# A graph attention layer: slots without a neighbour get an index beyond the table, and the gathers are bounded

## What was changed

Where a slot holds no neighbour its index is raised to 2^20, with one to two more VectorE operations ahead of `index`, and every gather has a bound, beyond which a row is passed over instead of fetched. As such a slot of SBUF is then not written, GpSimd clears `x_raw` ahead of H's gathers and three parts of the ring `kv` behind them (after `positions_made`, ahead of A's gathers). The declarations of the semaphores are left out here.

```diff
@@ -87,6 +87,7 @@
 BANKS_FILLED = [[i] for i in range(4)] + [g[u:u + 2] for g in GROUPS[1:TABLE_GROUPS] for u in (0, 2)] + [
     [32], [33, 34], [35, 36], [37, 38], [39, 40], [41, 42]]
 STAGES = 4
+FAR = 2.0 ** 20
 
 
 def with_query(i):
@@ -191,6 +192,9 @@
         spread_rest = sb("spread_rest", [P, MAX_CANDS * FOLDS], I32)
         found = [sb(f"found{t}", [P, 8 * r.rounds]) for t, r in enumerate(TILES)]
         index = sb("index", [P, SLOTS], U32)
+        found_either = sb("found_either", [P, SLOTS])
+        far_if_none = sb("far_if_none", [P, SLOTS])
+        far = sb("far", [P, 1])
         own_edges_sb = sb("own_edges_sb", [P, len(TILES)], I32)
         worst = sb("worst", [P, WORST])
         worst_of_row = sb("worst_of_row", [P, 1])
@@ -588,13 +597,17 @@
             def gather_tokens(j):
                 n = next(n for n, (first, last) in enumerate(RAW_GATHERS) if first <= j < last)
                 pool.indirect_dma_start(x_raw[:, j, :], None, table,
-                                        bass.IndirectOffsetOnAxis(ap=index[:, j:j + 1], axis=0)).then_inc(raw_in[n], 16)
+                                        bass.IndirectOffsetOnAxis(ap=index[:, j:j + 1], axis=0),
+                                        bounds_check=TABLE_ROWS - 1, oob_is_err=False).then_inc(raw_in[n], 16)
 
             def gather(n):
                 for j in range(*GATHERS[n]):
                     pool.indirect_dma_start(kv[:, j, :], None, kv_dram,
-                                            bass.IndirectOffsetOnAxis(ap=index[:, j:j + 1], axis=0)).then_inc(kv_in[n], 16)
-
+                                            bass.IndirectOffsetOnAxis(ap=index[:, j:j + 1], axis=0),
+                                            bounds_check=N - 1, oob_is_err=False).then_inc(kv_in[n], 16)
+
+            nc.gpsimd.memset(x_raw[:, 1:, :], 0.0).then_inc(raw_clear, 1)
+            pool.wait_ge(raw_clear, 1)
             pool.wait_ge(index_made, 1)
             for j in range(*TILES[H].near):
                 gather_tokens(j)
@@ -616,6 +629,10 @@
                                             pattern=[[PARTS, HEAVY]], channel_multiplier=-1).then_inc(const_step, 1)
                     pool.wait_ge(const_step, 8)
                     nc.gpsimd.memset(heavy_rows[0:FIRST_PARTS, 0:1], 1.0).then_inc(sums_made, 1)
+            pool.wait_ge(positions_made, 1)
+            for a, b in ((12, 24), (24, 36), (38, 49)):
+                nc.gpsimd.memset(kv[:, a:b, :], 0.0).then_inc(ring_clear, 1)
+            pool.wait_ge(ring_clear, 3)
             pool.wait_ge(index_made, 2)
             for q in range(TABLE_GROUPS):
                 pool.wait_ge(kv_stored[q], 64 if q == 0 else 16)
@@ -1134,6 +1151,7 @@
                                         ).then_inc(heavy_step_made, 1)
                 nc.vector.tensor_scalar(part_turn[:], part[:], 3, None, ALU.logical_shift_right
                                         ).then_inc(heavy_step_made, 1)
+                nc.vector.memset(far[:], FAR).then_inc(far_made, 1)
                 dve.wait_ge(heavy_step_made, 1)
                 nc.vector.tensor_tensor(part_first[:], first_row[:], part_fold[:], ALU.logical_shift_left
                                         ).then_inc(heavy_step_made, 1)
@@ -1181,9 +1199,23 @@
                 slots = TILES[t].slots
                 return found[t][:, 0:slots] if t in (H, A, C) else found[t][:, slots - 1::-1]
 
-            def rows_at(slots, found_a, found_b):
-                nc.vector.scalar_tensor_tensor(index[:, slice(*slots)], found_a, 0.0, found_b, ALU.max, ALU.max
-                                               ).then_inc(index_made, 1)
+            def rows_at(slots, found_a, found_b=None, least=0.0):
+
+                cols = slice(*slots)
+                count = rows_count[0] = rows_count[0] + 1
+                if found_b is not None:
+                    nc.vector.tensor_tensor(found_either[:, cols], found_a, found_b, ALU.max).then_inc(either_made, 1)
+                    either_count[0] += 1
+                    dve.wait_ge(either_made, either_count[0])
+                    found_a = found_either[:, cols]
+                dve.wait_ge(far_made, 1)
+                nc.vector.scalar_tensor_tensor(far_if_none[:, cols], found_a, least,
+                                               far[:].broadcast_to([P, slots[1] - slots[0]]), ALU.is_lt, ALU.mult
+                                               ).then_inc(far_if_none_made, 1)
+                dve.wait_ge(far_if_none_made, count)
+                nc.vector.tensor_tensor(index[:, cols], found_a, far_if_none[:, cols], ALU.max).then_inc(index_made, 1)
+
+            rows_count, either_count = [0], [0]
 
             def note_bias(t, least):
                 r = TILES[t]
@@ -1203,8 +1235,7 @@
                 dve.wait_ge(heavy_coded, 1)
                 find(H, heavy_codes, heavy_rest, 0.0)
                 dve.wait_ge(round_found, rounds_before(H + 1))
-                nc.vector.tensor_scalar(index[:, slice(*TILES[H].near)], in_slots(H), float(POSITIONS), None, ALU.max
-                                        ).then_inc(index_made, 1)
+                rows_at(TILES[H].near, in_slots(H), None, float(POSITIONS))
                 note_bias(H, float(POSITIONS))
                 nc.vector.tensor_scalar(worst[:, WORST_AT[H]:WORST_AT[H] + 1], found[H][:, TILES[H].slots:TILES[H].slots + 1],
                                         float(POSITIONS), None, ALU.subtract).then_inc(worst_noted, 1)
@@ -1231,18 +1262,18 @@
                 dve.wait_ge(round_found, rounds_before(t + 1))
                 if t == A:
                     n = SHARED_AB[0] - r.near[0]
-                    rows_at((r.near[0], SHARED_AB[0]), in_slots(A)[:, 0:n], in_slots(A)[:, 0:n])
+                    rows_at((r.near[0], SHARED_AB[0]), in_slots(A)[:, 0:n])
                 elif t == B:
                     n, m = SHARED_AB[0] - TILES[A].near[0], SHARED_AB[1] - SHARED_AB[0]
                     rows_at(SHARED_AB, in_slots(A)[:, n:], in_slots(B)[:, 0:m])
-                    rows_at((SHARED_AB[1], r.near[1]), in_slots(B)[:, m:], in_slots(B)[:, m:])
+                    rows_at((SHARED_AB[1], r.near[1]), in_slots(B)[:, m:])
                 elif t == C:
                     n = SHARED_CE[0] - r.near[0]
-                    rows_at((r.near[0], SHARED_CE[0]), in_slots(C)[:, 0:n], in_slots(C)[:, 0:n])
+                    rows_at((r.near[0], SHARED_CE[0]), in_slots(C)[:, 0:n])
                 else:
                     n, m = SHARED_CE[0] - TILES[C].near[0], SHARED_CE[1] - SHARED_CE[0]
                     rows_at(SHARED_CE, in_slots(C)[:, n:], in_slots(E)[:, 0:m])
-                    rows_at((SHARED_CE[1], r.near[1]), in_slots(E)[:, m:], in_slots(E)[:, m:])
+                    rows_at((SHARED_CE[1], r.near[1]), in_slots(E)[:, m:])
                 note_bias(t, 0.0)
                 nc.vector.tensor_scalar(worst[:, WORST_AT[t]:WORST_AT[t] + r.chunks], cand[:, 7:r.cands:8],
                                         float(POSITIONS), None, ALU.subtract).then_inc(worst_noted, 1)
```

More of the change, by code:

```diff
@@ L317, in graph_layer @@
         value_bias_kept = sem("value_bias_kept")
+        either_made = sem("either_made")
+        far_if_none_made = sem("far_if_none_made")
+        far_made = sem("far_made")
+        raw_clear = sem("raw_clear")
+        ring_clear = sem("ring_clear")
         stat6_made = sem("stat6_made")
```

## The computation

```python
n = x.shape[0]                                     # 4096 rows, 128 wide
qkv = layer_norm(x, g1, be1) @ w_qkv               # 8 heads of 16
scores = jnp.einsum('nhd,mhd->hnm', q, k) * SCALE
scores = jnp.where((adj != 0)[None, :, :], scores, -jnp.inf)
attn = jax.nn.softmax(scores, axis=-1)
out = jnp.einsum('hnm,mhd->nhd', attn, v).reshape(n, DIM)
x = x + out @ w_proj + b_proj
x = x + jax.nn.gelu(layer_norm(x, g2, be2) @ w1 + b1) @ w2 + b2

# the adjacency: sparse, with heavy rows first
_w = (1.0 + jnp.arange(4096)) ** (-0.5);  _w = _w / _w.mean()
_pij = jnp.clip(0.000976562 * _w[:, None] * _w[None, :], 0.0, 1.0)
adj = (uniform < _pij) | eye
```

## The kernel as it stood

| | us |
|---|---|
| Median of 3 runs (201.4 to 203.93) | 201.59 |
| The profiled execution's own time | 203.09 |
| Its span on the slowest core, core 4 | 201.3 |
| Spans of the cores | 190.8 to 201.3 |

### One profiled run, no edit

How to read it: one execution, slowest core, us unless ns; L and a number is a source line. 1 busy time by engine, 2 the same in 40 slices (tenths; PEclk the granted TensorE clock), 3 DMA queues, 4 the chain that set the end, 5 groups by cost and what they waited for, 6 DMA issues and landing times. The chain is left out here.

```text
span 201.3 us, 1477 instructions; the slowest of 8 cores (190.8 to 201.3 us)
## 1 busy us (share of the span) xinstructions
PE 94.6 (47%) x418; PEld 65.9 (33%) x418; DVE 75.8 (38%) x248; ACT 54.9 (27%) x117; POOL 55.2 (27%) x99
## 2 busy tenths in 40 slices
PE   7596691398701001950000530006304994987591
PEld 2375580166600000550000200001004982876381
DVE  5678400449181304320001440064697016971300
ACT  3475690338940330302103000000010005520430
POOL 7977300000387710057500012000177500000000
PEclk9999669579955555585555585555555797599858
DMA  5899999635899999999999998510069860000001
GB/s 132 213 324 136 147 144 195 272 138 208 180 250 239 192 138 133 112 116 115 103 67 50 50 70 79 106 48 3 0 52 42 40 100 1 3 0 26 0 2 36
DMA packets 8510, 21.45 MB, mean 107 GB/s; under 512 B 1713, under 2 KB 4146, under 8 KB 7474
## 3 DMA queue, kind: packets, MB, share of 16 engines
q0 software_dynamic: 2000, 5.25, 40.7%
q1 hardware_dynamic: 6498, 16.07, 26.4%
HBM read 16.85 MB, written 4.46 MB: 106 GB/s over the span
## 5 line engine op out<-in xcount | busy, mean ns | idle before, releaser
L595 POOL DMA_INDIRECT kv<-keys_values,index x35 | 35.8, 1023 | 99.8 <-DVE index L1185 59.6
L700 PE MATMUL ps_c<-position,ones_half 1*128 1x512 f16 x8 | 4.7, 591 | 70.6 <-DVE others L1161 46.1
L686 PE MATMUL ps_kv<-w_centred,x_t 128*128 128x256 f32 (+1 forms) x86 | 23.9, 426 | 4.0 <-issue 2.2
L700 PEld LDWEIGHTS ps_c<-position,ones_half 1*128 1x128 f16 x8 | 0.8, 98 | 73.4 <-issue 73.4
L991 ACT ACTIVATE nonzero<-adj_sb 128x2048 bf16<-128x2048 uint32 x6 | 11.5, 1910 | 42.9 <-DMA adj_sb<-in_own_adj 42.9
L1297 DVE TENSOR_TENSOR stage<-kv,queries 128x1024 f32<-128x1024 f32 (+1 forms) x3 | 3.5, 1180 | 44.1 <-DMA kv<-keys_values,index 44.1
L686 PEld LDWEIGHTS ps_kv<-w_centred,x_t 128*128 128x128 f32 x86 | 16.8, 205 | 7.9 <-ACT x_t L958 2.5
L973 ACT ACTIVATE stage<-ps_kv,rstd 128x256 f32<-128x256 f32 x28 | 11.3, 472 | 10.7 <-DMA keys_values<-stage 7.7
L1219 DVE MAX8 cand<-ps_c 128x8 int32<-128x128 f32 (+1 forms) x14 | 5.9, 461 | 16.4 <-PE ps_c L714 8.6
L590 POOL DMA_INDIRECT x_raw<-in_table,index x10 | 10.7, 1071 | 2.6 <-issue 2.6
L996 ACT ACTIVATE stage<-s_msk 128x184 f32<-128x184 f32 x1 | 0.4, 356 | 37.5 <-DVE s_msk L1324 37.5
(11 more groups left out here) (200 smaller groups left out, 184.3 us busy)
## 6 DMA issues: line engine op xcount, KB each, us to landing
adj_sb<-in_own_adj SPq DMA_DIRECT2D x8, 1024.0 KB, 20.1
keys_values<-stage SPq DMA_DIRECT2D x7, 512.0 KB, 12.2
x_sb<-in_table SPq DMA_DIRECT2D x8, 256.0 KB, 3.7
kv<-keys_values,index POOLq DMA_INDIRECT x35, 28.2
keys_values<-kv SPq DMA_DIRECT2D x4, 128.0 KB
w_sb<-in_w SPq DMA_DIRECT2D x2, 256.0 KB
kv<-in_heavy_adj SPq DMA_DIRECT2D x1, 256.0 KB, 3.0
out<-x SPq DMA_DIRECT2D x2, 128.0 KB, 2.0
```

Source lines behind the costliest of these rows:

```text
L595: pool.indirect_dma_start(kv[:, j, :], None, kv_dram, bass.IndirectOffsetOnAxis(ap=index[:, j:j + 1], axis=0)).then_inc(kv_in[n], 16)
L686: mm = nc.tensor.matmul(bank[:, cols[0]:cols[1]], x_t[q % 2][:, at:at + P], weights, start=True, stop=True)
L700: nc.tensor.matmul(ps_c[:, cols], ones_half[:], position[:, cols], start=True, stop=False)
```

## On the chip

The edit saved 20.1% of the run time.

The changed kernel took 161.58 us (median of 10 runs, 160.41 to 163.26) against 201.94 us (10 runs, 200.55 to 204.23) for the kernel before on the same chip: a ratio of 0.7995, 95% interval 0.796 to 0.803. Each ratio is that of the executions in which neither half of the chip ran slow, so it can differ a little from the quotient of the two medians. The slowest core of the profiled execution is core 4 again.

The account below looks back on a forecast made before the run. The prediction took the DMA queues to be the limit from 53 us on: 201.6 - 26 (light tiles) - 8 (heavy gathers) + 3 (additions) = 170.6, some 2 us more off for latency, giving 168.5 us, range 155 to 187.

Parts of the forecast that it names:

- where it acts: From 53 us on, the DMA queues are the limit, not an engine; VectorE goes from one gather's landing to the next.
- the three waits of VectorE for gathered rows: VectorE idle 8.4, 22.9 and 12.7 us before 77.2, 110.1 and 132.8 us, each wait delaying the next tile's search.
- The last nine gathers: They land 9.9 us after issue, hold nobody up and give nothing.
- how many slots are empty: Light tiles: about 60% of what is fetched is row 0 for nobody; heavy tile: seven tenths of its ten gathers.
- 14.6 gathers' worth, or 26 us at 1.8 us: Light tiles' gathers from 53 us on: removing the empty slots' fetches saves 26 us, all on the path.
- 2 more for latency: The three VectorE waits also carry latency behind the backlog, so some 2 us more go.
- the clears of the ring "free" in an idle stretch: Some 9 us of GpSimd clears within an idle stretch of 30.7 us, put at no cost.
- 8 us less 1.5 for its clear: Heavy gathers, where VectorE waits 13.5 us for the adjacency: 8 us counted saved; clearing their slots first costs about 1.5 us.
- a passed-over row still takes its place as a descriptor: Rival, in the DMA queue: nothing is removed and the additions remain, 205 us; chance of slower 0.06.
- The additions: Two short VectorE operations before each index, about 0.4 us in each of four stages.

## Looking back

### Why the prediction was right in its direction and range, and which terms missed

The forecast was 168.5 us with a range of 155 to 187; the kernel took 161.58 us, 40.4 us less than before where 33.1 were expected.

**The main cause.** Before the change every slot without a neighbour read one and the same row (one per table), and that repetition kept the DMA engines busy on which VectorE waited; the change takes it away. With as many rows fetched as before, but another one for each partition and slot (and with no bound and no clears), the kernel took 154.91 us against 199.27; with all of them aimed at one row again, row 2000 in place of row 0, it took 197.36 us against 200.09. The time that the packets of the gather queue took, counted over 16 engines, was 81.9 us before, 19.4 us with spread rows, 73.2 us with the other single row and 8.5 us after the change. The bound helps because it takes away the repeated row; that the rows are passed over and not fetched adds nothing that shows: with the ring's clears out of the way of VectorE the changed kernel takes 0.7704 (0.7605 to 0.7802) of the time before, and the one with spread rows 0.7779 (0.7722 to 0.7836).

**Right: where it acts.** The forecast put the limit in the DMA queues from 53 us on, and saw the three waits of VectorE for gathered rows, 44.1 us in all, on the path because they delay the searches and with them the next gathers. They fell to 8.9 us, and the stretches around them hold 38.1 of the 43.2 us that the slowest core gained. The last nine gathers hold nobody up, as said: the parts behind tile A's third piece changed by 1.0 us together.

**Right: how many slots are empty.** 60% was estimated for the light tiles. On core 4 the queue moved 2.47 MB with the heavy tile's gathers left unbounded and 1.96 MB with all bounded, so the heavy tile's bound saves 0.51 of its 0.655 MB, 78% where seven tenths were estimated. Of the light tiles' 4.59 MB (tiles A, B, C and E) 1.82 are left, so 60% are gone.

**The step that failed: "14.6 gathers' worth, or 26 us at 1.8 us".** It gave the empty slots of the light tiles that much of the queue's time, and so shared the queue time of a gather evenly among its rows, full or empty. A gather of all 128 rows took 81.9 / 45 = 1.82 us on average with the empty ones on one row, but 19.4 / 45 = 0.43 us with distinct rows. So the 40% that stayed did not cost 40%: 8.5 us are left of 81.9. With the change on the light tiles alone the kernel took 163.16 us against 199.27, 36.1 us less, where the forecast's terms for them (26, 2 more for latency, 1.6 of additions off) come to 26.4. The numbers of before held a hint: 128 rows of 1 KB in 1.8 us are 73 GB/s, while the slices of the same page between 30 and 70 us, with the table being stored, moved 138 to 272 GB/s.

**The step that failed in the other direction: the clears of the ring "free" in an idle stretch.** The stretch was idle for GpSimd, but with the heavy gathers relieved the adjacency arrived earlier, and VectorE's `tensor_scalar` that marks the second half of tile A's adjacency fell beside the clears: 8.80 us instead of 1.23, with the search for tile A's neighbours behind it. That happened on five of the eight cores of the profiled execution, with spans of 152.5 to 158.1 us, and not on the other three, with 142.4 to 144.0 us. Held back until VectorE was done with that marking, the same clears left the kernel at 154.49 us, a ratio of 0.7704 against 0.7995 of the change as made, 5.8 us less. So the heavy tile, put at 8 us less 1.5 for its clear (which took 1.2), brought 4.3 us as the change is made, and about 10 us with the ring cleared later: the term itself was rather too small, and what took the gain back was the clear that had been put at nothing. The Trainium skill, "SBUF — State Buffer", section "Who interferes with whom", has VectorE's `tensor_scalar` in a 2-port mode and a GpSimd instruction exclude each other for a whole instruction. The trace agrees that this `tensor_scalar` did not end until the clears had, and shows it held over three clears in a row; `bn_stats` operations that ran beside the delayed clear kept the 0.67 us that three of them take without one.

**The forecast's rival: a passed-over row still takes its place as a descriptor, 205 us.** It did not come about: 8.5 us of queue time are left in all, although the queue's packets number 2000 in both traces.

**The additions.** The operations added before the index were put at 0.4 us in each of four stages, 1.6 us. In the trace the time from the last `max8` of a search to the operation behind the index grew by 0.21, 0.60, 0.27 and 0.60 us, 1.7 us together. In the total they are not seen: the kernel with one single row has them all and took 0.9876 (0.9768 to 0.9983) of the time before.

### What to carry to other kernels

A padded index should not be a constant. Give the padding rows of their own (here 31 times the partition plus the slot, from one `iota`), or pass them over; here the first brought 22% and the second 20%, or 23% with the clear moved (the 22 and the 23 are not apart beyond their intervals), and spreading needs neither a clear nor a bound. When a gather moves far fewer bytes per microsecond than loads beside it, look first at how many of its indices are equal. And an idle stretch of GpSimd is only free for a clear while no VectorE instruction falls in it that stands still beside one, as the `tensor_scalar` on the adjacency did here; ask where such instructions move once the change has made their inputs early.

### What the runs showed of the hardware that was not expected

- Rows of 512 B to 1 KB fetched by indirect DMAs took 0.43 us of 16 engines' time for 128 when distinct, 0.59 us when equal within one gather but different between gathers (157.4 us in all), and 1.6 to 1.8 us when about 3,700 of a core's 5,760 fetches met the same row (78% of the heavy tile's 1,280, 60% of the light tiles' 4,480; there are two tables, so one row in each). Where in the memory or in the DMA engines the time goes was not looked into, nor how few distinct rows suffice.
- The repeated row held up the traffic beside it as well: half of the 1 MB loads of the adjacency landed within 20.1 us before, 12.5 us with spread rows and 10.0 us after. Their queue's own time hardly changed (0.264 x 201.3 = 53.1 us before, 0.320 x 158.1 = 50.6 us after), so they waited rather than ran slower.
- The bounded gather took GpSimd slightly longer, 1.00 us instead of 0.95 in the median. Rows passed over left no bytes in the trace, but the count of packets stayed at 2000.
- Three clears of GpSimd, back to back for 7.65 us, kept a VectorE instruction waiting for all three, not for one: 8.57 to 9.30 us instead of 1.23 on five cores. On three of the five it was listed as begun 0.07 to 0.56 us ahead of the first clear, while a gather instruction of GpSimd was still running.
